# Table lookups all in pairs, and the last tile's banks emptied by VectorE

### Which function is being tuned?

```python
e = jnp.stack([tbl_0[ids[:, 0]], tbl_1[ids[:, 1]], ..., tbl_25[ids[:, 25]]], axis=1)
T = jnp.concatenate([dense[:, None, :], e], axis=1)        # 512 x 27 x 128
Z = jnp.einsum('bnd,bmd->bnm', T, T)
z = Z[:, iu0, iu1]                                         # 351 pairs
h = jnp.concatenate([z, dense], axis=1)                    # 479
h = jnp.maximum(h @ W_top1 + b_top1, 0.0)                  # 512
h = jnp.maximum(h @ W_top2 + b_top2, 0.0)                  # 256
y = h @ W_top3
```

### What does the change do?

The two groups of one table become one group of two, so all six groups are pairs. The first pair's tables are loaded in halves and rounded in quarters; the low part is made in quarters for every group. The row ids come on ScalarE's queue, behind the first pair's ids. Four warm-up transposes fewer are issued. TensorE takes the first group with high and low parts interleaved, and turning, layer-1 and layer-3 calls are moved. VectorE in place of ScalarE copies the last tile's turned banks into `vectors`, and three of the last tile's four dense matmuls come ahead of the second half of its gram.

```diff
-LOOK_GROUPS = [(0,), (1,), (2, 3), (4, 5), (6, 7), (8, 9), (10, 11)]
+LOOK_GROUPS = [(0, 1), (2, 3), (4, 5), (6, 7), (8, 9), (10, 11)]
-WARM_UP = 38
+WARM_UP = 34
+HALF_TABLE = CHUNKS // 2
+PIECE = 2
-W1_SPACING, W1_FROM, W2_FROM = 2, CHUNKS * 4 + 4, CHUNKS * 5 + 6
-FIRST_PAIR_GROUPS = 2
+W1_SPACING, W1_FROM, W2_FROM = 2, CHUNKS * 3 + 4, CHUNKS * 4 + 6
+PLACES = 2
+def high_pieces(g, c=CHUNKS):
+    return -(-c // PIECE) if g == 0 else CHUNKS // PIECE + g
 def low_pieces(g, c=CHUNKS):
-    return sum(CHUNKS // low_chunks(e) for e in range(g)) + -(-c // low_chunks(g))
+    return CHUNKS // PIECE * g + -(-c // PIECE)
 # SyncE's queue
+            def load_first_half_tables(h):
+                a, b = h * HALF_TABLE, h * HALF_TABLE + HALF_TABLE
+                for i in LOOK_GROUPS[0]:
+                    r = i * min(ROWS)
+                    sp.dma_start(table_sb[0][:, i, a:b],
+                                 stacked[r:r + LOADED_PARTS * CHUNKS, :].rearrange("(p c) d -> p c d", c=CHUNKS)[:, a:b])\
+                      .then_inc(s_first_tables[h], 16)
             sp.dma_start(ids_all[:], ids).then_inc(s_ids, 16)
-            sp.dma_start(row_ids_sb[:], row_ids).then_inc(s_row_ids, 16)
-            load_tables(0)
+            load_first_half_tables(0)
+            load_first_half_tables(1)
             load_ids(1)
             load_tables(1)
-            load_ids(2)
-            load_tables(2)
             sp.dma_start(dense_rows[:], dense.rearrange("(j p) d -> p j d", p=TILE)).then_inc(s_dense, 16)
-            for g in range(3, NGROUPS):
+            for g in range(2, NGROUPS):
 # TensorE
+            def layer1_dense_last(a, b):
+                pe.wait_ge(s_h1, LAST if b == CHUNKS1 else LAST - 1)
+                for c in range(a, b):
+                    pe.matmul(layer1_out(LAST, c), w1_sb[:, SLABS, c * 128:c * 128 + 128],
+                              dense_t[:, LAST * TILE:LAST * TILE + TILE], start=True, stop=False)
-            look_high_first(0)
-            look(1, 0, 8)
+            look(0, 0, 8)
             turn_dense()
+            look(1, 0, 4)
+            turn(0, 0)
+            look(1, 4, 8)
+            turn(0, 1)
             look(2, 0, 4)
-            turn(0, 0)
+            turn(0, 2)
             look(2, 4, 8)
-            turn(0, 1)
-            look(3, 0, 4)
-            turn(0, 2)
-            look(3, 4, 8)
             turn(0, 3)
-            look(4, 0, 8)
+            look(3, 0, 8)
             turn(1, 0)
-            look(5, 0, 4)
+            look(4, 0, 4)
             turn(1, 1)
-            look(5, 4, 8)
+            look(4, 4, 8)
             turn(1, 2)
...
             turn(2, 0)
-            turn(2, 1)
...
             gram_half(1, 0)
+            turn(2, 1)
             layer1_dense(1)
...
             layer1_pairs(1, 0, 2)
+            layer3(0)
+            layer1_dense(2)
             gram_half(2, 1)
             layer1_pairs(1, 2, 4)
-            layer3(0)
             turn(3, 0)
-            layer1_dense(2)
             layer2(1, 0, 2)
             turn(3, 1)
+            layer3(1)
+            layer1_pairs(2, 0, 2)
             turn(3, 2)
-            layer1_pairs(2, 0, 2)
             turn(3, 3)
-            layer3(1)
             gram_half(LAST, 0)
             layer1_pairs(2, 2, 4)
+            layer1_dense_last(0, 3)
             gram_half(LAST, 1)
-            layer1_dense(LAST)
+            layer1_dense_last(3, 4)
 # ScalarE
             act.dma_start(to, source).then_inc(s_lookup_ids[0], 16)
+            act.dma_start(row_ids_sb[:], row_ids).then_inc(s_row_ids, 16)
+            def split_high_first():
+                for c in range(0, CHUNKS, PIECE):
+                    act.wait_ge(s_first_tables[c // HALF_TABLE], 16 * len(LOOK_GROUPS[0]))
+                    act.copy(high_place(0)[:, :, c:c + PIECE], table_place(0)[:, :, c:c + PIECE]).then_inc(s_high, 1)
...
             relu1(1)
-            take_set(3, 0)
             relu2(1)
-            take_set(3, 1)
-            take_set(3, 2)
-            take_set(3, 3)
             move_half(3, 0)
 # VectorE
+            def take_set(t, k):
+                n = turned_item(t, k)
+                dve.wait_ge(s_vec, n)
+                dve.wait_ge(s_turned, n + 1)
+                dve.tensor_copy(set_columns(t, k), turned[n % 2][:, 0:len(tile_set(t, k)), :]).then_inc(s_vec, 1)
-            for c in range(CHUNKS):
-                one_hot(0, c)
-            for c in range(0, CHUNKS, low_chunks(0)):
-                split_low(0, c)
-            for g in range(1, NGROUPS):
+            for g in range(NGROUPS):
...
                 for c in range(CHUNKS):
                     one_hot(g, c)
-                    if (c + 1) % low_chunks(g) == 0:
-                        split_low(g, c + 1 - low_chunks(g))
+                    if (c + 1) % PIECE == 0:
+                        split_low(g, c + 1 - PIECE)
...
                 move_pairs(t)
+            for k in range(NSETS):
+                take_set(LAST, k)
             for h in range(2):
                 fold(LAST, h)
                 move_half(LAST, h)
```

More of the change, by code:

```diff
@@ L104 @@
 assert NSETS == -(-len(FIRST_TABLES) // SET)
-W1_SPACING, W1_FROM, W2_FROM = 2, CHUNKS * 4 + 4, CHUNKS * 5 + 6
-FIRST_PAIR_GROUPS = 2
+W1_SPACING, W1_FROM, W2_FROM = 2, CHUNKS * 3 + 4, CHUNKS * 4 + 6
+PLACES = 2
 def tables_before(g):
     return sum(len(members) for members in LOOK_GROUPS[:g])
-def low_chunks(g):
-    return CHUNKS // 2 if len(LOOK_GROUPS[g]) == 1 else CHUNKS // 4
+def high_pieces(g, c=CHUNKS):
+    return -(-c // PIECE) if g == 0 else CHUNKS // PIECE + g
 def low_pieces(g, c=CHUNKS):
-    return sum(CHUNKS // low_chunks(e) for e in range(g)) + -(-c // low_chunks(g))
+    return CHUNKS // PIECE * g + -(-c // PIECE)
 def place(i):
@@ L217, in build @@
         s_row_ids = sem("s_row_ids")
+        s_first_tables = [sem(f"s_first_tables{h}") for h in range(2)]
         s_table = [sem(f"s_table{p}") for p in range(NGROUPS)]
@@ L264, in load_ids @@
             def load_ids(g):
-                if g > FIRST_PAIR_GROUPS:
+                if g >= PLACES:
                     sp.wait_ge(s_onehot, CHUNKS * (g - 1))
@@ L271, in load_tables @@
             def load_tables(g):
-                if g > FIRST_PAIR_GROUPS + 1:
+                if g >= TABLE_RING:
                     sp.wait_ge(s_low, low_pieces(g - 3))
@@ L337, in turn @@
                 last.then_inc(s_turned, 1)
[L339 to L343, removed]
-                for c in range(CHUNKS):
[L345 to L353, removed]
             def look_ready(g):
-                if g > FIRST_PAIR_GROUPS:
+                if g >= PLACES:
                     pe.wait_ge(s_kept_act, tables_before(g - 1))
-                pe.wait_ge(s_high, g + 1)
+                if g > 0:
+                    pe.wait_ge(s_high, high_pieces(g))
             def look_high(g, c):
                 n, first = CHUNKS * g + c, first_sample(g)
+                if g == 0 and c % PIECE == 0:
+                    pe.wait_ge(s_high, high_pieces(g, c + 1))
                 pe.wait_ge(s_onehot, n + 1)
@@ L403, in layer1_dense @@
                 if t >= 2:
-                    pe.wait_ge(s_h1, t if t == LAST else t - 1)
+                    pe.wait_ge(s_h1, t - 1)
                 for c in range(CHUNKS1):
                     pe.matmul(layer1_out(t, c), w1_sb[:, SLABS, c * 128:c * 128 + 128],
-                              dense_t[:, t * TILE:t * TILE + TILE], start=(c == 0 or t == LAST), stop=False)
+                              dense_t[:, t * TILE:t * TILE + TILE], start=(c == 0), stop=False)
+            def layer1_dense_last(a, b):
[3 more added lines that the diff above has]
+                              dense_t[:, LAST * TILE:LAST * TILE + TILE], start=True, stop=False)
             def layer1_pairs(t, a, b):
@@ L610, in relu2 @@
                 last.then_inc(s_h2, 1)
-            split_high(0)
+            split_high_first()
             split_high(1)
+            take_kept(0)
+            take_dense()
             split_high(2)
-            take_kept(0)
+            take_set(0, 0)
             take_kept(1)
-            take_dense()
+            take_set(0, 1)
             split_high(3)
-            take_set(0, 0)
+            take_set(0, 2)
             take_kept(2)
-            take_set(0, 1)
+            take_set(0, 3)
             split_high(4)
-            take_set(0, 2)
             take_kept(3)
-            take_set(0, 3)
             split_high(5)
-            take_kept(4)
-            split_high(6)
             take_set(1, 0)
             take_set(1, 1)
-            take_kept(5, 0, TILE)
-            take_kept(5, TILE, BATCH)
+            take_kept(4, 0, TILE)
+            take_kept(4, TILE, BATCH)
             take_set(1, 2)
@@ L635, in _ @@
             act.wait_ge(s_pairs_init, 1)
-            take_kept(6, TILE, 2 * TILE)
+            take_kept(5, TILE, 2 * TILE)
             move_pairs(0)
@@ L639, in _ @@
             take_set(2, 1)
```

(8 more changed lines are left out.)

### What does the profiler show before the change?

How to read it: one execution, slowest core, us unless ns; L and a number is a source line. 1 busy time by engine, 2 the same in 40 slices (tenths; PEclk the granted TensorE clock), 3 DMA queues, 4 the chain that set the end, 5 groups by cost and what they waited for, 6 DMA issues and landing times.

```text
span 142.5 us, 3484 instructions
## 1 busy us (share of the span) xinstructions
PE 108.2 (76%) x1524; PEld 89.4 (63%) x1524; DVE 64.5 (45%) x148; ACT 60.0 (42%) x103; POOL 61.6 (43%) x64
## 2 busy tenths in 40 slices
PE   5999999974342231599999435959999969997994
PEld 5986888851211110278888324939898857986982
DVE  2499999970122101192999601107027206017510
ACT  4143994094300000099767400010865807646632
POOL 1588877787777776067865772050000000000000
PEclk9999999997555555558999955596999999999999
DMA  4999987949312211019626321010000000000000
GB/s 65 333 417 366 368 336 175 361 137 359 106 48 55 54 48 45 18 43 245 200 75 173 103 55 41 0 37 5 2 5 5 5 5 5 0 5 5 0 5 1
DMA packets 6947, 15.35 MB, mean 108 GB/s; under 512 B 2035, under 2 KB 3059, under 8 KB 6932
## 3 DMA queue, kind: packets, MB, share of 16 engines
q1 hardware_dynamic: 4932, 11.06, 22.3%
q0 software_dynamic: 1856, 3.80, 9.9%
q10 hardware_dynamic: 144, 0.26, 1.1%
HBM read 15.12 MB, written 0.00 MB: 106 GB/s over the span
## 4 chain that ended last, share of the span: by engine, by line
PE 57%; issue 21%; ACT 9%; DVE 8%; DMA 3%; ACTq 0%; DVEq 0%
PE kept_ps L367 17%; PE kept_ps L375 16%; PE gram L395 8%; DVE onehot L678 5%; ACT pairs L541 4%; PE turned L336 4%; DMA ids_sb<-lookup_ids 3%; PE kept_ps L419 3%; PE kept_ps L432 3%; ACT vectors L579 3%; PE kept_ps L408 2%; DVE low L686 2%; ACT table_sb L601 1%; PE kept_ps L450 1%; PE turned L450 1%
## 5 line engine op out<-in xcount | busy, mean ns | idle before, releaser
L318 POOL DMA_INDIRECT rows<-table,ids_all x58 | 60.9, 1050 | 32.8 <-issue 16.5
L678 DVE TENSOR_SCALAR onehot<-ids_sb,row_ids_sb 125x1024 fp32r<-125x1024 int32 (+2 forms) x56 | 34.3, 657 | 23.4 <-remote 19.7
L367 PE MATMUL kept_ps<-onehot,high 125*128 125x512 f32 (+1 forms) x88 | 32.9, 443 | 8.7 <-issue 8.6
L375 PE MATMUL kept_ps<-onehot,low 125*128 125x512 f32 (+1 forms) x88 | 31.5, 427 | 7.4 <-issue 7.1
L579 ACT COPY vectors<-turned 128x512 f32<-128x512 f32 (+1 forms) x16 | 15.4, 1007 | 41.0 <-remote 28.1
L367 PEld LDWEIGHTS kept_ps<-onehot,high 125*128 125x128 f32 x88 | 18.5, 220 | 13.8 <-issue 11.4
L375 PEld LDWEIGHTS kept_ps<-onehot,low 125*128 125x128 f32 x88 | 19.0, 217 | 12.7 <-issue 8.1
L395 PE MATMUL gram<-vectors 128*32 128x27 f32 x1024 | 14.8, 200 | 9.6 <-issue 9.4
L395 PEld LDWEIGHTS gram<-vectors 128*32 128x32 f32 x1024 | 12.0, 114 | 12.7 <-issue 11.7
L686 DVE TENSOR_TENSOR low<-table_sb,high 125x512 fp32r<-125x512 f32 x24 | 16.2, 678 | 8.2 <-ACT high L559 5.6
L696 DVE COPY table_sb<-gram 128x192 f32<-128x192 f32 x8 | 2.9, 358 | 36.3 <-PE gram L395 36.3
(11 more groups left out here) (47 smaller groups left out, 59.1 us busy)
## 6 DMA issues: line engine op xcount, KB each, us to landing
table_sb<-stacked SPq DMA_DIRECT2D x12, 512.0 KB
ids_sb<-lookup_ids SPq DMA_DIRECT2D x5, 512.0 KB
w_sb<-w SPq DMA_DIRECT2D x4, 256.0 KB
rows<-table,ids_all POOLq DMA_INDIRECT x58
w_sb<-w SPq DMA_DIRECT2D x1, 512.0 KB
ids_sb<-lookup_ids ACTq DMA_DIRECT2D x1, 256.0 KB, 4.6
ids_sb<-lookup_ids SPq DMA_DIRECT2D x1, 256.0 KB
dense_rows<-dense SPq DMA_DIRECT2D x1, 256.0 KB, 8.8
```

Source lines behind the costliest of these rows:

```text
L318: pool.indirect_dma_start(rows[:, t % ROW_TILES, g, :], None, tables[tile_tables(t)[g]], bass.IndirectOffsetOnAxis(ids_all[:, first_id + g ...
L367: pe.matmul(bank(i)[:, first:], high[slot][:, at, c, :], onehot[:, n % ONEHOT_RING, j, first:], start=(c == 0), stop=False)
L375: last = pe.matmul(bank(i)[:, first:], low[slot][:, at, c, :], onehot[:, n % ONEHOT_RING, j, first:], start=False, stop=(c == CHUNKS - 1))
L678: dve.tensor_scalar(onehot[:, chunk % ONEHOT_RING, 0:n, first:], ids_sb[slot][0:TABLE_PARTS, at:at + n, first:], row_ids_sb[:, c:c + 1], N ...
```

### How fast was the old version?

| | before |
|---|---|
| median of three runs | 144.34 us |
| profiled execution, its own time | 144.34 us |
| profiled execution, span | 142.5 us |
| TensorE matmuls busy | 108.2 us (76%) |
| TensorE weight loads busy | 89.4 us (63%) |
| VectorE busy | 64.5 us (45%) |
| ScalarE busy | 60.0 us (42%) |
| GpSimd busy | 61.6 us (43%) |
| chain of waits: TensorE | 57% |
| chain of waits: issue | 21% |
| chain of waits: ScalarE | 9% |
| chain of waits: VectorE | 8% |
| granted TensorE clock, mean | 0.844 |

### What did the forecast say?

TensorE was taken as the bound up to 31 us and from 61 to 77, with a thin stretch between that no engine explained. 144.3 - 1.6 (start) - 1.1 (end) = 141.6 us, range 132 to 147.

### Faster or slower?

The kernel now needs 2.5% more time.

| | before | changed |
|---|---|---|
| median | 144.83 us (143.04 to 147.13, 12 runs) | 148.54 us (146.85 to 150.35, 12 runs) |
| ratio, 95% interval | | 1.025 (1.019 to 1.031): slower by 1.9 to 3.1% |
| profiled execution, its own time | 144.34 us | 147.39 us |
| profiled execution, span | 142.5 us | 145.6 us |

A forecast was written before the change was run, and what follows sets the result against it.

The forecast's parts named there:

- the end of the kernel, a gain of 1.1 us: Last tile: copies leave ScalarE for idle VectorE, and dense matmuls fill the gap between the last gram halves; 1.1 us less.
- The start, a gain of 1.6 us: First two tables' lookups: shorter VectorE work and TensorE following closer, against ids landing later; net 1.6 us less.
- the estimated 1.0: At the start, larger first ids, with the row ids behind them, were to cost 1.0 us.
- VectorE's shorter work: At the start, VectorE's work for the first two tables was to take 7.7 us instead of 8.8, 1.1 us less.
- follow by 0.4 us: At the start, interleaved TensorE was to finish some 0.4 us behind VectorE instead of 1.9, 1.5 us less.
- The thin stretch: From 38 to 55 us, TensorE completes ten matmuls in 17 us; expected to stay, ending near 60 us, no cause claimed.
- strongest way to a slower kernel: Thin stretch starts earlier or a second opens: ten more matmuls at 1.7 us each, less the gain, about 156 us.

### Why was the prediction wrong?

The forecast was 141.6 us, faster by about 2%, in a range of 132 to 147; measured were 148.54 us, slower by 2.5%.

**The main cause.** The new order of TensorE's calls in the last tiles costs more than the new lookups bring. With that order alone undone the changed kernel took 142.21 us instead of 148.54 and became faster than before: the ratio to the kernel before went from 1.025 to 0.985 (0.980 to 0.990), 4.0% or some 5.8 us. Two moves share the loss, and putting either back alone gains more than the noise: with only the turning of the last banks and layer 3 of tile 1 put back the kernel took 144.92 us (ratio 0.994, 0.987 to 1.001), with only layer 3 of tile 0 and the dense matmuls of tile 2 put back 145.40 us (1.005, 0.995 to 1.015).

**What the late turns do, in the trace.** In the new order the last banks are turned only behind layer 3 and layer 1, so their copies are exposed: TensorE waits 1.57 us ahead of the last gram, where before had 0.15. With only this move left in, the stretch from layer 2 of tile 1 to the last gram took 7.13 us against 5.41 with the whole order undone, 1.72 us more, at a clock of 1.00 in both.

**What the moved filler does, in the trace.** The filler is two calls: layer 3 of tile 0 and the dense matmuls of tile 2. They (together 1.6 us) had filled the time in which VectorE folds the gram of tile 2 and ScalarE moves its pairs and then does the relu of tile 1, 4.0 us from the fold to layer 2 of tile 1 in all eight profiled kernels. Moved ahead of the gram half that the fold waits for, they leave TensorE idle for 2.10 us where it had waited 0.52. That idle time is not all lost: with the old order the gram half has a pause of 1.35 to 1.84 us, with the new one of 0.33 at most, and layer 2 of tile 1 starts 12.05 to 13.16 us behind that of tile 0 with the filler moved and 12.00 to 12.69 without, two ranges that overlap. What stands out is the granted clock behind the wait. In the changed kernel it was 0.50 to 0.52 from 122 to 125 us, the lower of its two levels (1.2 instead of 2.4 GHz), and 0.80 in the mean up to the last gram. With only the filler's move left in, TensorE was busy for 6.66 us in that stretch at a mean of 0.75, instead of 5.01 at 1.00.

Between layer 2 of tile 0 and the last layer 3 the changed kernel took 34.84 us, 31.13 with the order undone: 0.73 up to layer 2 of tile 1, 1.76 of busy time, most of it the lower clock, and 1.17 more waiting for the copies. These 3.7 us are what the two profiled executions show, and the runs show more. The profiled execution of the changed kernel lay 1.2 us under its median and that with the order undone 1.7 us above; from 78 to 101 us, where both have the same calls, the clock was 0.85 in the first and 0.70 in the second. In which stage the rest falls was not seen.

The Trainium skill, "TensorE: Matmul & The Clock Gate", Part 1, says that the slow clock is the default and that activity releases it. The trace agrees in kind (1.00 ahead of the 2.10 us wait, 0.80 on average behind it). The clock fell in the three profiled executions with a wait of 2.10 us and in none of the four with 0.50 to 0.52. Yet with the order alone in the kernel before, a 2.08 us wait left the clock at 1.00; what decides between the two is not settled by these runs.

**The step that failed: the end of the kernel, a gain of 1.1 us.** The prediction looked at the two small waits there (0.52 and 0.15 us), took the rest of TensorE as full, and so counted the freed copies and the last tile's early dense matmuls as gain. They gained nothing that shows: 142.21 us with them and the old order, 142.28 without them. The moved calls were given no price; the prediction never asked what they had been covering. The 0.52 us was small because the filler stood in front of it; take the filler away and the same wait was 2.10 us, with the low clock behind it, and the 0.15 us became 1.57 because the banks were turned late. In place of a gain of 1.1 us the end brought a loss of some 5.8.

**VectorE in place of ScalarE.** Predicted as a relief, it gave none that shows: with only the copies back on ScalarE the changed kernel took 147.13 us, still slower than before. With the old order the three last copies take VectorE 2.76 us and took ScalarE 2.51 in the kernel with only the lookups changed. Either way they start when TensorE has turned the banks, and the last gram waits 0.40 us behind VectorE and 0.16 behind ScalarE.

**The start, a gain of 1.6 us.** With only the lookups changed the kernel took 142.28 us against 144.67, so 2.4 us were gained, with a wide interval (ratio 0.966 to 0.999). The sign and size were near, the place was not, so the hit is luck. VectorE did begin 0.97 us later, as the estimated 1.0, but the first two tables were done at 16.49 us in the changed kernel and 16.09 with the lookups alone, against 16.06: nothing gained. The prediction counted VectorE's shorter work and let TensorE follow by 0.4 us; but TensorE had 32 matmuls at 0.23 us to do, 7.4 us, and took 7.84 us for them before (from 8.22) and 8.06 in the changed kernel (from 8.43): it was already the limit. Where the gain lies the profiles show only roughly, since executions differ there by 2 us with the same calls. The first set of tile 1 is turned at 67.1 to 69.0 us in the six kernels with the new lookups, against 68.4 and 68.6 in the two with the old ones; from there to layer 1 of tile 0, the stretch of the first grams and the last lookups, they took 29.9 to 32.2 us against 32.7 and 34.9 (five of the six with one turned bank less, some 0.4 us). Why there was not tried.

**The thin stretch stays: right in kind.** This is the stretch in which TensorE completed ten matmuls from 38 to 55 us, and 13 in the changed kernel, at a clock of 0.50. It was 29.1 us long before (31.0 to 60.1) and 28.4 us in the changed kernel (25.2 to 53.6). It moved forward by 6 us with its length, and the work behind it reached the same point, the first turned set of tile 1, at 69.03 us against 68.39: the stretch is not tied to a moment near 60 us, as the prediction had it. The prediction's strongest way to a slower kernel was that this stretch starts earlier, or a second one opens, and ten more matmuls run at 1.7 us each. It did start earlier, but it also ended earlier, and the loss came elsewhere. The sum for that way, about 156 us, should have been 159 (141.6 and 17.0), and either lies outside the range of 132 to 147.

### What carries over to other kernels?

A short wait in an in-order queue says nothing of what the wait would be without the calls in front of it: before moving a call on a full engine, find which other engine's work it covers, and price the wait that it uncovers and what the clock may do behind it. A saving on a feeding engine is worth nothing where the fed engine has the longer sum of work from its first instruction on. When several edits come together and the sum disappoints, undo the order of calls separately from the change of engine; here one lost some 6 us and the other changed nothing that the runs show.

### What did the runs show of the hardware?

In the thin stretch TensorE's results are taken up long after their records end. In the changed kernel the first gathered set is turned by 21.16 us in TensorE's records, and ScalarE's copy that waits only for it starts at 39.60 us; the lookups of the second group end at 24.82 us, and the copy of their bank starts at 54.38 us. First TensorE's two records, then ScalarE's:

```profile
20.56 0.60 PE L346 MATMUL turned<-identity,rows 128*128 128x128 f32 x4
...
24.20 0.62 PE L372 MATMUL kept_ps<-onehot,low 125*128 125x512 f32 x2
```

```profile
39.60 1.02 ACT L589 COPY vectors<-turned 128x512 f32<-128x512 f32 x1 [15.49 <-remote]
54.38 1.10 ACT L577 COPY vectors<-kept_ps 128x512 f32<-128x512 f32 x1 [13.77 <-remote]
```

The Trainium skill, "Perfetto Trace Analysis", section "Summary: the profiler window per engine type", says that a TensorE record ends at an estimate and that the passing on of its semaphore is not in it. That fits a record that ends early; a delay of 15 us and more it does not explain, and no run here separated its cause. All eight profiles of this case have such a stretch.

A copy of a full turned bank took 1.03 us on VectorE (119.82 us, changed kernel) and 1.04 us on ScalarE (121.21 us, before); three in a row took VectorE 2.76 us with the order undone and ScalarE 2.51 with only the lookups changed. For these banks VectorE is no faster.
